# A four-layer transformer kernel on eight cores: first load, loads in pieces, fewer warming products, and the last expert added to token rows

**Profile.** The page is one execution under the profiler, slowest core; times in us unless marked ns, Lnnn a source line. Parts: engine busy times, 40 slices in busy tenths (PEclk is TensorE's granted clock), DMA queues, the critical chain, the costliest instruction groups (busy, mean ns, idle before and its releaser), DMA issues.

```text
span 206.0 us, 5322 instructions; the slowest of 8 cores (204.9 to 206.0 us)
## 1 busy us (share of the span) xinstructions
PE 193.1 (94%) x1850; PEld 162.3 (79%) x1850; DVE 166.1 (81%) x583; ACT 145.9 (71%) x400; POOL 82.7 (40%) x112
## 2 busy tenths in 40 slices
PE   7999999999999989899998999999899999999980
PEld 6877887899779977667786777868467999999960
DVE  2269999888999679989999799888980888877773
ACT  4266776747788326999769999888989499757720
POOL 1169314591341524320000101907016549956751
PEclk9999999999999999999999999999999999999998
DMA  5796000899917750012000000531326200960001
GB/s 136 169 201 173 5 2 6 103 150 246 197 28 159 150 216 2 3 20 96 3 2 3 0 0 3 129 140 19 138 80 234 100 2 3 243 169 3 2 2 51
DMA packets 11483, 17.44 MB, mean 85 GB/s; under 512 B 1728, under 2 KB 8384, under 8 KB 11456
## 3 DMA queue, kind: packets, MB, share of 16 engines
q1 hardware_dynamic: 11168, 16.57, 33.4%
q10 hardware_dynamic: 288, 0.52, 1.1%
HBM read 16.27 MB, written 0.82 MB: 83 GB/s over the span
## 4 chain that ended last, share of the span: by engine, by line
PE 58%; DVE 24%; issue 6%; ACT 5%; POOL 5%; POOLq 0%; DVEq 0%; ACTq 0%
PE shared L721 6%; PE shared L586 5%; DVE e L1126 4%; PE outs L593 4%; PE outs L706 4%; DVE e L1138 4%; PE shared L588 3%; PE shared L587 3%; ACT e L991 3%; PE scores L778 3%; PE turned L688 3%; PE scores L664 2%; PE outs L813 2%; PE shared L746 2%; PE turned L794 2%
## 5 line engine op out<-in xcount | busy, mean ns | idle before, releaser
L991 ACT ACTIVATE e<-e,neg_max 128x256 f32<-128x256 f32 x64 | 31.7, 507 | 1.0 <-DVE neg_max L1126 1.0
L954 ACT ACTIVATE pT<-turned 128x512 f32<-128x512 f32 (+1 forms) x48 | 26.1, 594 | 3.7 <-PE turned L794 3.2
L1341 POOL TENSOR_TENSOR h_lo<-pT,h_hi 128x256 fp32r<-128x256 f32 x33 | 23.7, 740 | 9.7 <-ACT h_hi L1030 9.6
L1126 DVE CUSTOM_DVE_ANT_0 e<-scores,bias 128x256 f32<-128x256 f32 x64 | 23.3, 420 | 2.2 <-PE scores L778 1.9
L1138 DVE TENSOR_SCALAR e<-e,inv_sum 128x256 f32<-128x256 f32 x64 | 20.6, 365 | 1.1
L586 PE MATMUL shared<-xT_hi,w_hi 128*128 128x256 f32 x64 | 20.0, 312 | 0.5 <-DVE xT_lo L1080 0.3
L1321 POOL TENSOR_TENSOR rstd<-var_eps,minus_half 128x1 f32<-128x1 f32 (+1 forms) x12 | 7.1, 596 | 30.6 <-DVE var_eps L1155 30.4
L778 PE MATMUL scores<-kT,qT 64*128 64x256 f32 x128 | 18.2, 401 | 1.0 <-DVE neg_max L1126 1.0
L794 PE MATMUL turned<-ident,e 128*128 128x128 f32 x128 | 17.3, 276 | 1.5 <-DVE e L1138 1.0
L1316 POOL TENSOR_TENSOR experts_lo<-raw,experts_hi 128x384 fp32r<-128x384 f32 x9 | 8.9, 1019 | 24.3 <-ACT experts_hi L923 24.3
L587 PE MATMUL shared<-xT_lo,w_hi 128*128 128x256 f32 x64 | 18.0, 281 | 0.0
(11 more groups left out here) (215 smaller groups left out, 571.4 us busy)
## 6 DMA issues: line engine op xcount, KB each, us to landing
bias<-line_scratch SPq DMA_DIRECT2D x16, 192.0 KB, 6.6
raw<-in_w_qkv SPq DMA_DIRECT2D x10, 256.0 KB, 9.0
v<-comb_scratch SPq DMA_DIRECT2D x4, 512.0 KB, 5.3
qT<-comb_scratch SPq DMA_DIRECT2D x4, 512.0 KB, 8.8
raw<-in_experts SPq DMA_DIRECT2D x3, 576.0 KB, 3.8
raw<-in_experts SPq DMA_DIRECT2D x2, 768.0 KB, 4.9
w_out<-in_w_out SPq DMA_DIRECT2D x2, 512.0 KB, 4.5
raw<-in_w_qkv ACTq DMA_DIRECT2D x2, 256.0 KB, 3.8
```

Source lines behind the costliest of these rows:

```text
L954: act.activation(pT[0:rows, b, part], turned[0:rows, part], ACT.Copy).then_inc(ready.sem, 1)
L991: ins = act.activation(part, part, ACT.Exp, bias=neg_max[:, b, c:c + 1], scale=-1.0, accum_out=prob_sum[:, b, c:c + 1])
L1126: dve.tensor_tensor_reduce(e[:, b, c * SEQ:(c + 1) * SEQ], scores[:, par, qt * SEQ:(qt + 1) * SEQ], bias[:, half * HALF + 2 * pair + par, ...
L1341: pool.tensor_tensor(h_lo[:, g % RING, :], h[:, g % 3 * SEQ:(g % 3 + 1) * SEQ], h_hi[:, g % RING, :].bitcast(F32), ALU.subtract).then_inc( ...
```

**Timings so far.**

- time, median of 3 runs: 208.77 us (208.54 to 209.14)
- profiled execution, its own time: 207.76 us
- its span (slowest core): 206.0 us
- cores, shortest to longest span: 204.9 to 206.0 us
- granted TensorE clock, cores: 0.989 to 0.996
- TensorE busy: 193.1 us (94%)
- TensorE weight loads: 162.3 us (79%)
- VectorE busy: 166.1 us (81%)
- ScalarE busy: 145.9 us (71%)
- GpSimd busy: 82.7 us (40%)
- HBM read: 16.27 MB

**Computes.**

```python
x = layernorm(x + L0_attn(x))   # RMS norm, 16 heads of 64, windows of 64 with 16 memory keys
x = layernorm(x + L0_ffn(x))    # weights and activations quantised to fp4 in blocks of 16
x = layernorm(x + L1_attn(x))   # 16 heads over 256 keys, relative position bias
x = layernorm(x + L1_ffn(x))    # 16 routed experts (8 chosen for a token) and a shared one

def L0_attn(x):
    h = x * rsqrt(mean(x * x) + eps) * gamma
    q, k, v = split(h @ w_qkv, 3)            # 128 -> 3 x 1024
    ...
    return out @ w_out

def L1_ffn(x):
    ...
    h = silu(x @ w_gate[e]) * (x @ w_up[e])
    y = sum_e combine[e] * (h @ w_down[e])
    return y + (silu(x @ shared_gate) * (x @ shared_up)) @ shared_down
```

**Modification.**

- The input is still the first transfer, but now the first two weight chunks no longer run beside it on ScalarE's queue: they come behind it on SyncE's, each in two pieces of 256 columns. ScalarE makes the high part and VectorE the low part of each piece, and the projections of two pairs wait only for their piece. gamma goes to ScalarE's queue.
- 5 products of zeros instead of 13.
- yT is the sum of the routed experts (for the last sequence without the shared one) plus the transposed residual, added in one VectorE instruction. The transposes become matmuls by the identity. For the last sequence the shared expert's fp32 product is then added to the token rows in the same bank. VectorE takes statistics and normalised values straight from that bank.
- The output is stored in four transfers of one tile of 128 tokens, not two of 256 tokens.
- The numbers of nearly all steps are others. Only some are shown; all the others differ in the same manner.

```diff
@@ -68,13 +68,19 @@
     return half * 3 + part
 
 
-def source(c):
+FIRST_CHUNKS = [chunk_of(part, 0) for part in range(2)]
+PIECE = CHUNK // 2
+
+
+def source(c, piece=None):
     half, part = divmod(c, 3)
-    return slice((part * 2 + half) * CHUNK, (part * 2 + half + 1) * CHUNK)
-
-
-def columns(c):
-    return slice(c * CHUNK, (c + 1) * CHUNK)
+    at = (part * 2 + half) * CHUNK
+    return slice(at, at + CHUNK) if piece is None else slice(at + piece * PIECE, at + (piece + 1) * PIECE)
+
+
+def columns(c, piece=None):
+    at = c * CHUNK
+    return slice(at, at + CHUNK) if piece is None else slice(at + piece * PIECE, at + (piece + 1) * PIECE)
 
 
 def tiles_of(s):
@@ -115,7 +121,8 @@
     return {
 
 
-        "rms": each(seqs), "scale": each(seqs), "mem": each(range(2)), "turn0": each(seqs), "w0": each(chunks), "qk0": pairs, "v0": half_tiles,
+        "rms": each(seqs), "scale": each(seqs), "mem": each(range(2)), "turn0": each(seqs),
+        "w0": [(c, piece) for piece in range(2) for c in FIRST_CHUNKS] + [(c, None) for c in chunks if c not in FIRST_CHUNKS], "qk0": pairs, "v0": half_tiles,
         "S0": half_tiles, "E0": half_tiles, "D0": half_tiles, "T0": half_tiles, "V0": half_tiles, "O0": half_tiles, "P0": each(tiles),
         "norm_attn0": each(tiles),
 
...
-    "rms": (0, 5),
-    "scale": (2, 11),
-    "mem": (9, 32),
-    "turn0": (4, 19),
-    "w0": (1, 3, 6, 15, 16, 20),
-    "warm": (7, 8, 22, 23, 80, 87, 107, 108, 113, 131, 156, 157, 166, 167, 204, 205),
-    "yT": (418, 479),
-    "y": (476, 488),
-    "norm_ffn1": (480, 489),
...
+    "rms": (0, 11),
+    "scale": (1, 16),
+    "mem": (10, 26),
+    "turn0": (4, 22),
+    "w0": (2, 3, 6, 7, 9, 19, 21, 51),
+    "warm": (5, 8, 20, 24, 89, 105, 107, 119, 157, 159, 161, 180, 182, 203, 210, 217),
+    "yT": (425, 485),
+    "y": (481, 488),
+    "norm_ffn1": (490, 491),
...
@@ -209,7 +216,7 @@
 GROUP = 4
 BANKS = 5
 
-WARMING = 13
+WARMING = 5
 
 WARMS = 16
 
@@ -335,7 +342,7 @@
         x_loaded = [sem(f"x_loaded{s}") for s in range(SEQS)]
         first_loaded, mask_loaded, mem_k_loaded, mem_v_loaded = (
             sem(x) for x in ("first_loaded", "mask_loaded", "mem_k_loaded", "mem_v_loaded"))
-        w0_loaded = [sem(f"w0_loaded{c}") for c in range(CHUNKS)]
+        w0_loaded = {step[1:]: sem(f"w0_loaded{n}") for n, step in enumerate(x for x in plan if x[0] == "w0")}
         w1_loaded = [sem(f"w1_loaded{c}") for c in range(CHUNKS)]
         we_loaded = [sem(f"we_loaded{c}") for c in range(len(E_CHUNKS))]
         w_out0_loaded, w_out1_loaded, ffn_loaded, emb_loaded = (
@@ -346,9 +353,8 @@
 
         w_hi_ready = marks("w_hi_ready", ("w0", "w1", "we"))
 
-        first_chunks = [chunk_of(part, 0) for part in range(2)]
         w0_ready = {who: Marks(sem(f"w0_ready_{name}"),
-                               [x for x in plan if x[0] == "w0" and (x[1] in first_chunks) == (who == "d")])
+                               [x for x in plan if x[0] == "w0" and (x[1] in FIRST_CHUNKS) == (who == "d")])
                     for who, name in (("d", "dve"), ("p", "pool"))}
         w1_ready = marks("w1_ready", ("w1", "we"))
         mem_k_placed = marks("mem_k_placed", ("mem",))
@@ -367,6 +373,8 @@
         bank_full = marks("bank_full", EMPTIED_BY)
 
         def emptied_by(step):
+            if step[0] == "y":
+                return ""
             if step[0] == "qk0":
                 return "d" if step[3] == PAIRS - 1 else "a"
             if step[0] == "qk1":
@@ -378,12 +386,14 @@
         def bank_of(step):
             return shared[:, bank_full.number[step] % 2, :]
 
-        def w0_done(c):
-            return w0_ready["d" if c in first_chunks else "p"].after(("w0", c))
+        def w0_done(c, piece=1):
+            return w0_ready["d"].after(("w0", c, piece)) if c in FIRST_CHUNKS else w0_ready["p"].after(("w0", c, None))
 
         def wait_emptied(engine, step):
             for who in emptied_by(step):
                 engine.wait_ge(*bank_read[who].after(step))
+            if step[0] == "y":
+                engine.wait_ge(*final.after(("norm_ffn1", step[1])))
 
         scores0_full, row_max = marks("scores0_full", ("S0",), 2), marks("row_max", ("S0",), 2)
         shifted0, exp0_ready = marks("shifted0", ("S0",), 2), marks("exp0_ready", ("E0",), 2)
@@ -398,7 +408,8 @@
         NORM = {"P0": "norm_attn0", "down": "norm_ffn0", "P1": "norm_attn1", "y": "norm_ffn1"}
         stats_ready, moments_ready, var_ready, rstd_ready = (
             marks(x, NORM) for x in ("stats_ready", "moments_ready", "var_ready", "rstd_ready"))
-        normed = marks("normed", NORM.values())
+        normed = marks("normed", [x for x in NORM.values() if x != "norm_ffn1"])
+        final = marks("final", ("norm_ffn1",), QT)
 
         w_steps, x_steps, h_steps = marks("w_steps", ("wq",)), marks("x_steps", ("qx",)), marks("h_steps", ("qh",))
         x_sub, xq_ready = marks("x_sub", ("xq",)), marks("xq_ready", ("xq",))
@@ -452,6 +463,10 @@
             cols = slice(n * E_COLS + m * P, n * E_COLS + (m + 1) * P)
             return hi[:, cols], lo[:, cols]
 
+        def last_summed(s):
+
+            return ALL - 1 if s < SEQS - 1 else ALL - 2
+
         def comb_group(s, g):
             tok = slice(s * SEQ, (s + 1) * SEQ)
             if g < EXPERTS // GROUP // 2:
@@ -489,11 +504,14 @@
         def _(sp):
 
             sp.dma_start(X[:, 0:SEQ].rearrange("p (t d) -> p t d", d=P), x_rows[:, 0:QT, :]).then_inc(x_loaded[0], 16)
+            for c in FIRST_CHUNKS:
+                sp.dma_start(raw[:, columns(c, 0)], d["w_qkv_0"][:, source(c, 0)]).then_inc(w0_loaded[c, 0], 16)
             sp.dma_start(ident[:, :], d["ident"]).then_inc(first_loaded, 16)
-            sp.dma_start(gamma[:, :], d["gamma"]).then_inc(first_loaded, 16)
-            later_chunks = [chunk_of(part, half) for half in range(2) for part in range(3)][len(first_chunks):]
+            for c in FIRST_CHUNKS:
+                sp.dma_start(raw[:, columns(c, 1)], d["w_qkv_0"][:, source(c, 1)]).then_inc(w0_loaded[c, 1], 16)
+            later_chunks = [chunk_of(part, half) for half in range(2) for part in range(3)][len(FIRST_CHUNKS):]
             sp.dma_start(raw[:, columns(later_chunks[0])], d["w_qkv_0"][:, source(later_chunks[0])])\
-              .then_inc(w0_loaded[later_chunks[0]], 16)
+              .then_inc(w0_loaded[later_chunks[0], None], 16)
             sp.dma_start(X[:, SEQ:].rearrange("p (t d) -> p t d", d=P), x_rows[:, QT:, :]).then_inc(x_loaded[1], 16)
             sp.dma_start(mem_k[:, :], d["mem_k"]).then_inc(mem_k_loaded, 16)
             sp.dma_start(mask[:, :], d["mask"]).then_inc(mask_loaded, 16)
@@ -505,7 +523,7 @@
                         sp.dma_start(to, d["mem_v"][:, half * HALF:(half + 1) * HALF, :]).then_inc(mem_v_loaded, 16)
                 if half == 0:
                     for c in later_chunks[1:]:
-                        sp.dma_start(raw[:, columns(c)], d["w_qkv_0"][:, source(c)]).then_inc(w0_loaded[c], 16)
+                        sp.dma_start(raw[:, columns(c)], d["w_qkv_0"][:, source(c)]).then_inc(w0_loaded[c, None], 16)
             sp.dma_start(emb[:, :], d["emb"]).then_inc(emb_loaded, 16)
             sp.dma_start(onehot, d["onehot"]).then_inc(emb_loaded, 16)
             for m, name in enumerate(("w_gate", "w_up")):
@@ -566,11 +584,10 @@
                         sp.dma_start(comb_group(s, g), d["comb"][s, g * GROUP:(g + 1) * GROUP, :].unsqueeze(0)
                                      .broadcast_to([P, GROUP, SEQ])).then_inc(comb_loaded[s][g], 16)
                 elif kind == "norm_ffn1":
-                    s = at[0]
-                    sp.wait_ge(*normed.after(step))
-                    sp.dma_start(out_rows[:, s * QT:(s + 1) * QT, :], seq_of(x_in, s).rearrange("p (t d) -> p t d", d=P))\
-                      .then_inc(stored, 16)
-            sp.wait_ge(stored, 16 * SEQS)
+                    for n, t in enumerate(tiles_of(at[0])):
+                        sp.wait_ge(*final.after(step, n + 1))
+                        sp.dma_start(out_rows[:, t, :], tile_of(x_in, t)).then_inc(stored, 16)
+            sp.wait_ge(stored, 16 * TILES)
 
         @block.tensor
         def _(pe):
@@ -618,11 +635,10 @@
                     bank = start_bank(step)
                     wait_emptied(pe, (f"turn{kind[2]}", s))
                     for part in range(2):
-                        if s == 0 and pair == 0:
-                            if kind == "qk0":
-                                pe.wait_ge(*w0_done(chunk_of(part, half)))
-                            else:
-                                pe.wait_ge(*w1_ready.after(("w1", chunk_of(part, half))))
+                        if s == 0 and kind == "qk0" and pair % 2 == 0:
+                            pe.wait_ge(*w0_done(chunk_of(part, half), pair // 2))
+                        elif s == 0 and kind == "qk1" and pair == 0:
+                            pe.wait_ge(*w1_ready.after(("w1", chunk_of(part, half))))
```

(102 more changed lines are left out.)

**After the run.** Run time went up by 6.2%.

The changed kernel takes 221.82 us (median of 4 runs, 221.06 to 222.8) against 208.91 us (208.54 to 209.14) for the kernel before, run beside it: 1.0622 times as long (95% interval 1.0575 to 1.067), 12.9 us slower.

What follows compares the result with a forecast made beforehand. The prediction took the start as bound by TensorE's own warming and the middle by a nearly full TensorE. 208.77 us less 1.5 at the start and 0.7 at the end, zero for reordering, gave 206.6; range 205.0 to 208.3.

Steps and rivals of the forecast that it cites:

- the reordering: Between start and end of the kernel: TensorE nearly full and its work unchanged, so the new step order counts zero.
- the start: First transpose begins with the input, 2.8 us earlier, after five zero products instead of 13; 1.5 us counted as lasting.
- a part is given back: Second half's projections: 1.6 us of slack; three more transfers of about 0.45 us issue ahead of their weights may take some.
- its strongest other way: Between zero products and projections: low clock some 4 us, second half's weights 1.3 us later, 209.6 us; slower given 0.08.
- The 0.42 us records of zero products: Before the first transpose: nine records fill 3.82 us, 0.42 us each; five products (ten records) would end near 5.4 us.
- the end: After the routed experts' sum at 198.96 us: last statistics start near 200.35, 0.7 us earlier; the store ends about as before.
- the two terms: Kernel's end, ahead of the last statistics: transposes take 0.41 us, the last expert's product at most 0.40.

**Why the prediction of a faster kernel was wrong.**

**Main cause.** The forecast was 206.6 us; the change takes 221.8 against 208.9. It set the reordering at zero, since TensorE was nearly full and its work the same. That step failed. The new order of the steps, and not the new code, costs the time: the new code with the steps in their old order took 208.44 us, 13.4 us less than with the new. The order decides what runs *beside* what. It moved the six GpSimd subtractions that make the low parts of the second attention's weights (128x512 in fp32, 1.28 us each): four of them now run within the quantisation of the first feed-forward part, a serial chain of VectorE instructions for which TensorE waits. With these six cut to 16 columns and the order left new, the kernel took 215.0 us; with them whole but moved to other places, 215.4. So what these subtractions collide with costs 6.4 to 6.8 us. These are differences of medians; by the ratios to the kernel before, run beside each, the order costs 13.8 us (good to about 1 us) and the six subtractions 7.4 to 7.5 (good to about 2).

**How it works.** From the timeline of the changed kernel, where VectorE and GpSimd run at the same time:

```profile
64.90 1.32 POOL L1330 TENSOR_TENSOR w_lo<-raw,w_hi 128x512 fp32r<-128x512 f32 x1 [0.68 <-ACT w_hi L927]
65.00 1.60 DVE L239 TENSOR_TENSOR ffn_hidden<-ffn_hidden,ffn_h_inverse 128x352 f32<-128x352 f32 x1
66.52 0.33 DVE L243 TENSOR_SCALAR ffn_power<-ffn_power 128x352 f32<-128x352 f32 x1
68.55 1.40 DVE L243 TENSOR_SCALAR ffn_power<-ffn_power 128x352 f32<-128x352 f32 x1
```

An operation on two SBUF operands takes 0.51 us alone and 1.60 when a subtraction of GpSimd has started just before; a TENSOR_SCALAR on one SBUF operand, 0.33 and 1.40. That is 1.1 us on top, a little less than a subtraction's 1.3, as if VectorE stood until GpSimd was done. The Trainium skill, "SBUF — State Buffer", section "Who interferes with whom", states it so: a VectorE instruction with two SBUF inputs and a GpSimd one that reads SBUF share ports, whoever starts first keeps them for its whole instruction, and the other stands; this trace agrees (1.60 us for 0.51). The same section leaves VectorE instructions with at most one SBUF input free, outside the two-port modes that it says tensor_scalar can enter; the trace agrees for a product of SBUF and PSUM in the same chain, which kept its 0.47 us beside a subtraction in the kernel before. The TENSOR_SCALAR above was held with one SBUF input; that it ran in such a mode is not shown by any run here.

```profile
58.36 1.28 POOL L1304 TENSOR_TENSOR w_lo<-raw,w_hi 128x512 fp32r<-128x512 f32 x1 [0.90 <-ACT w_hi L912]
58.46 0.94 DVE L1189 TENSOR_TENSOR ffn_hidden<-ffn_hidden,shared 128x352 f32<-128x352 f32 x2
```

**Why blocked VectorE time came back as more.** The chain from the maximum of the hidden values to the last step of the quantisation took 13.0 us (61.1 to 74.1) for 8.6 before. TensorE idled 4.4 us behind it, the granted clock was 0.50 (the lower of its two levels, 1.2 GHz) in the next 4 us and 0.67 in the 4 after, and from there to the residual addition it took 4.7 us for 2.7. With 1.8 us from ahead of the chain these are the 8.3 us by which the addition came later (78.9 for 70.6).

**The rest of the order.** The new code with the old order up to the last of the six subtractions and the new order after it took 213.9 us: the late part costs 5.5 us more than the old order. With 6.4 to 6.8 for the six subtractions that is about 12 of the 13.4; the last 1 to 1.5 us isn't assigned, and is no more than the noise of the differences. Of the late part's 5.5, cutting GpSimd's subtractions for the experts' weights, which lie beside the softmax scaling of the second attention, gave 2.3 us of the median back (211.65 us; 1.6 by the ratios), and cutting the bytes of the second sequence's routing weights, for whose reload VectorE waited 4.1 us, gave 1.3 (212.65 us; 1.2). Neither gain is clear of the noise of the times; for the first there is a second sign, the second attention's last statistics at 162.5 us for 165.6 without the cut, where the old order has 162.7. The two were not combined, nor was the first cut tried with the old order, where it might win something too; so some 2 us of the late part stay open.

**What the forecast had of the start.** It said that with five zero products instead of thirteen the first transpose starts with the ready input, 2.8 us earlier, and that 1.5 us of it last. The transpose did start 2.0 us earlier (7.29 for 9.33), but not with the input, ready at 6.2: it waited for the identity matrix, whose transfer now stands behind two weight pieces (issued at 2.21 us, in the kernel before at 1.23). The first projection was 1.56 us earlier (9.33 for 10.89), the second half's, behind GpSimd's late low parts, 0.6 (18.45 for 19.02): that a part is given back was said, but under-sized. By the first attention's output (42.5 us for 42.3) nothing was left. With the old order nothing was kept either: TensorE idled 2.2 us ahead of the first projection at 10.24, the granted clock was 0.65 and 0.50 in the two stretches of 4 us from 8 us on, and at 46 us the kernel was 1.4 us *behind* the one before. That is the low clock which the forecast had in its strongest other way, at 209.6 us; with the old order it came, and the kernel still took 208.44. With the new order the clock stays at 1.00 there, and only the first four products, up to 10.3 us, took 0.41 us or more for 0.28. (The 0.42 us records of zero products that the forecast took for a low clock lie in a stretch whose granted clock is given as 1.00, so its rows did not show that.) None of this makes a 221.8.

**What it had of the end.** It said that adding the residual in the copy and leaving the shared expert for the token rows starts the statistics 0.7 us earlier. Measured from the end of the routed experts, they start after 1.84 us for 2.10, so 0.26 earlier, and 0.25 with the old order. The mechanism was right and the two terms were under-sized: the identity products took 0.68 us and not 0.41, and the last expert's product, now four records, 0.61 and not "at most 0.40".

**Why the page misled.** The forecast read the share of busy time of TensorE (94%) as a limit that protects from reordering. But it is the order of the other engines that lets TensorE be so busy: the kernel before ran its pair of subtractions at 69.6 us, beside the residual addition that reads PSUM and took its 0.42 us. With the new order and the same work TensorE idled 23.0 us, for 12.9. The question not asked was: for each GpSimd instruction that moves, what does VectorE do beside it, and does TensorE wait for that? The step numbers told it: before, three of the six `w1` steps (116, 147, 148) stood ahead of the first feed-forward part's `hT` (149), in the new order five (90, 132, 142, 147, 149 against 151), so that four in a row run during the quantisation and not a pair behind it.

**What to carry to other kernels.**

A reordering isn't free because the work is the same: list the GpSimd instructions that read SBUF and what VectorE has beside them in the new order, and count each overlap with a VectorE instruction on two SBUF operands, or with an SBUF-to-SBUF TENSOR_SCALAR, as up to GpSimd's whole duration, paid where TensorE waits for that chain, plus what the clock loses behind the gap. To look for it after a run, compare the length of one shape at one line across the timeline: 0.51 and 1.60 us of the same instruction are the sign, and it shows as *busy* time, not as a wait. When one collision is moved away, look at once at where the moved instruction lands: here the subtractions moved out of the quantisation met the softmax scaling of the second attention (two scalings 1.90 us for 0.62), so that the 6.7 us won at the first place were 1.4 at the end; moved clear of both, 6.4.

**What the runs showed of the hardware.**

- The blocking is counted as busy time of VectorE: 166.1 us before, 175.5 after, for the same 583 instructions; 165.7 with the new code and the old order, 169.8 with the new order and the six subtractions cut to 16 columns. No row of idle time names it.
- In the quantisation chain the addition hardly depended on VectorE's own instruction: a 0.51 us and a 0.33 us one both grew by 1.1 us beside subtractions of 512 columns (1.28 us). With those cut to 16 columns the 0.51 us instructions took 0.51 to 0.53.
- It goes the other way too: a subtraction of 16 columns takes 0.22 us at the shortest, and one that started 0.1 us behind a 0.51 us VectorE instruction on two SBUF operands took 0.49.
- Not every VectorE instruction on SBUF is held: in the kernel before, two BATCH_NORM_STATS2 on one SBUF operand took 0.49 us beside the pair of subtractions at 69.6 us, as they do without one beside them.
- A gap of 4.4 us on TensorE took about 2 us more in the stretch behind it, where the granted clock was 0.50 and 0.67: twelve products 2.70 us for 1.73.
- With the same instructions in the old kernel the same move cost 2.6 us instead of 6.4 to 6.8: two stretched instructions and 1.6 us of idle TensorE against four and 4.4. The sign of such a collision can be forecast from the order, its size only roughly.
